# Attention heads of a whole transformer layer: where the first six rows of each head are scaled by their softmax sums

### Which function is being tuned?

```python
q = rmsnorm(x @ q_a_w.T, q_a_ln_w) @ q_b_w.T            # 16 heads, 128 plain + 64 rotary columns
kv = rmsnorm(ckv, kv_a_ln_w) @ kv_b_w.T                 # 128 key + 128 value columns per head
scores = jnp.einsum('bhqd,bhkd->bhqk', query, key_s) * SCALE
scores = jnp.where(causal[None, None], scores, -jnp.inf)
probs = jax.nn.softmax(scores.astype(jnp.float32), axis=-1).astype(query.dtype)
attn = jnp.einsum('bhqk,bhkd->bhqd', probs, v)
x = _layernorm(x + attn.transpose(0, 2, 1, 3).reshape(B, S, H * VD) @ o_w.T)
# then: x = _layernorm(x + (silu(x @ gate_w.T * gate_s) * (x @ up_w.T * up_s)) @ down_w.T * down_s)
```

### Which lines change?

For rows 0 to 5 of each head the scaling of `E` by the reciprocal moves from VectorE to ScalarE. ScalarE does it for row r - 1 right after the exponentials of row r, and so ahead of the copy out of `bank[7]` at row 6. VectorE still makes the reciprocals. The transposing DMA of these rows waits for the ScalarE scaling; rows 6 to 15 are as before.

```diff
+SHORT = 6
@@ h_sync
-        e.wait_ge(k.h_norm.h, R + 1)
+        if r < SHORT:
+            e.wait_ge(k.h_anorm.h, SHORT * h + r + 1)
+        else:
+            e.wait_ge(k.h_norm.h, (TC - SHORT) * h + r - SHORT + 1)
@@ h_vector, normalise(R)
         e.wait_ge(k.h_exp.h, G_AT[R + 1])
+        if R >= 4 and (R - 4) % TC < SHORT:
+            e.wait_ge(k.h_anorm.h, SHORT * ((R - 4) // TC) + (R - 4) % TC + 1)
...
         e.wait_ge(k.h_sum.h, k.h_sum.n)
+        if R % TC < SHORT:
+            return
         x = k.E[R % 4][:, 0:(R % TC + 1) * 128]
         k.h_norm.up(e.tensor_scalar_mul(x, x, st[:, s + 6:s + 7]))
@@ h_scalar, behind the exponentials of row r
+        if 0 < r <= SHORT:
+            o = 8 * ((R - 1) % 4)
+            x = k.E[(R - 1) % 4][:, 0:r * 128]
+            e.wait_ge(k.h_sum.h, G_AT[R])
+            k.h_anorm.up(e.activation(x, x, AF.Copy, scale=st[:, o + 6:o + 7]))
```

More of the change, by code:

```diff
@@ L1035, in build_program @@
         k.h_mm, k.h_max, k.h_neg, k.h_exp = sem("h_mm"), sem("h_max"), sem("h_neg"), sem("h_exp")
+        k.h_anorm = sem("h_anorm")
         k.h_sum, k.h_norm, k.h_pv, k.h_oout = sem("h_sum"), sem("h_norm"), sem("h_pv"), sem("h_oout")
```

### What did one profiled run look like?

The page is one execution under the profiler, slowest core; times in us unless marked ns, Lnnn a source line. Parts: engine busy times, 40 slices in busy tenths (PEclk is TensorE's granted clock), DMA queues, the critical chain, the costliest instruction groups (busy, mean ns, idle before and its releaser), DMA issues.

```text
span 3455.7 us, 41242 instructions; the slowest of 8 cores (3405.3 to 3455.7 us)
## 1 busy us (share of the span) xinstructions
PE 3145.2 (91%) x14736; PEld 1433.4 (41%) x14736; DVE 1287.6 (37%) x2258; ACT 631.2 (18%) x1280; POOL 193.2 (6%) x369
## 2 busy tenths in 40 slices
PE   6999998677677766999999999999999999999998
PEld 2444444333333332444444444444444444444443
DVE  2337623777777776353011131112441112211135
ACT  0111101555555544000000000010011100010000
POOL 1000000000000000000000000000000000000000
PEclk9899999999999997999999999999999999999999
DMA  9220221556555666647544555443574445544445
GB/s 169 44 37 6 37 41 28 102 95 107 105 102 101 108 121 115 166 147 116 95 79 74 94 112 90 74 79 65 90 180 78 75 81 104 110 76 77 76 68 150
DMA packets 391990, 317.17 MB, mean 92 GB/s; under 512 B 328880, under 2 KB 339120, under 8 KB 387184
## 3 DMA queue, kind: packets, MB, share of 16 engines
q0 software_dynamic: 52560, 178.90, 31.3%
q1 hardware_dynamic: 336928, 118.85, 16.6%
q10 hardware_dynamic: 2304, 16.78, 1.5%
HBM read 388.22 MB, written 25.17 MB: 120 GB/s over the span
## 4 chain that ended last, share of the span: by engine, by line
PE 80%; DVE 6%; issue 5%; DMA 5%; ACT 3%; DVEq 0%; SPq 0%; ACTq 0%; POOL 0%; POOLq 0%
PE wide L839 26%; PE wide L864 12%; PE bank L839 9%; PE wide L161 7%; PE wide L308 7%; PE wide L684 4%; PE bank L864 4%; DMA PT_odd<-E 3%; ACT E L607 2%; DVE hst L577 2%; PE bank L537 2%; PE wide L496 2%; PE wide L500 2%; PE bank L684 2%; DMA xf<-x_l 1%
## 5 line engine op out<-in xcount | busy, mean ns | idle before, releaser
L839 PE MATMUL wide<-OX,ring 128*128 128x512 bf16 x4224 | 920.2, 379 | 14.0 <-DMA ring<-gate_l 14.0
L839 PEld LDWEIGHTS wide<-OX,ring 128*128 128x128 bf16 x4224 | 413.6, 98 | 513.5 <-issue 16.1
L864 PE MATMUL wide<-ring,hin 128*128 128x512 bf16 x1980 | 437.1, 379 | 0.0
L607 ACT ACTIVATE E<-wide,hst 128x1024 bf16<-128x1024 f32 (+7 forms) x384 | 330.3, 863 | 362.0 <-DVE hst L579 178.6
L906 ACT ACTIVATE mid<-wide,gates_sb 128x512 f32<-128x512 f32 x176 | 120.7, 687 | 1371.1 <-PE wide L839 1370.6
L496 PE MATMUL wide<-K,OX 128*128 128x512 bf16 (+3 forms) x640 | 191.0, 365 | 150.4 <-ACT E L607 149.8
L839 PE MATMUL bank<-OX,ring 128*128 128x512 bf16 x1408 | 311.1, 379 | 0.0
L161 PE MATMUL wide<-xf,w_a 128*128 128x512 bf16 x1088 | 271.9, 418 | 27.4 <-DMA w_a<-wa_l 17.8
L864 PEld LDWEIGHTS wide<-ring,hin 128*128 128x128 bf16 x1980 | 193.7, 98 | 233.6
L939 DVE SCALAR_TENSOR_TENSOR hin<-wide,ups_sb,mid 128x512 bf16<-128x512 f32 x88 | 66.0, 751 | 536.4 <-PE wide L839 536.0
L939 DVE SCALAR_TENSOR_TENSOR hin<-bank,ups_sb,mid 128x512 bf16<-128x512 f32 x88 | 66.1, 751 | 530.7 <-PE bank L839 530.4
(11 more groups left out here) (115 smaller groups left out, 2285.8 us busy)
## 6 DMA issues: line engine op xcount, KB each, us to landing
ring<-gate_l POOLq DMA_DIRECT2D x88, 512.0 KB, 5.2
ring<-up_l POOLq DMA_DIRECT2D x88, 512.0 KB, 5.2
ring<-down_l POOLq DMA_DIRECT2D x75, 512.0 KB, 6.0
xst<-x ACTq DMA_DIRECT2D x16, 1024.0 KB, 5.2
out<-y SPq DMA_DIRECT2D x16, 1024.0 KB, 4.4
w_q<-qb_l POOLq DMA_DIRECT2D x24, 384.0 KB, 5.2
w_a<-wa_l POOLq DMA_DIRECT2D x17, 512.0 KB, 13.8
ow<-ow_l POOLq DMA_DIRECT2D x16, 512.0 KB, 7.7
```

The costliest lines, as they stand in the source:

```text
L607: k.h_exp.up(e.activation(k.E[R % 4][:, c:c + n], k.wide[(G_AT[R] + j) % 3][:, 0:n], AF.Exp, bias=st[:, s + 2:s + 3], accum_out=st[:, s + ...
L839: m = e.matmul(k.bank[b][:], k.ring[n % RING][:, d * 128:(d + 1) * 128], k.OX[:, d * S + c0:d * S + c0 + 512], start=(d == 0), stop=(d == ...
L864: m = e.matmul(k.bank[t][:], k.hin[:, c:c + 128], k.ring[place][:, kk * 512:(kk + 1) * 512], start=(a + kk == 0), stop=(a + kk == HC - 1))
```

### How fast was the old version?

| what | value |
|---|---|
| time before | 3781.23 us, median of 3 runs (3421.07 to 3961.99) |
| the profiled execution's own time | 3457.22 us |
| its span on the slowest core | 3455.7 us (other cores from 3405.3 us) |
| TensorE matmul busy | 3145.2 us, 91% of the span |
| VectorE busy | 1287.6 us, 37% |
| ScalarE busy | 631.2 us, 18% |
| 600 to 1200 us (heads), per 150 us | TensorE 103.9 to 107.4, VectorE 107.7 to 111.1, ScalarE 80.4 to 85.1 us |
| DMA share in the same stretches | 0.55 to 0.62 |

### Faster or slower?

About level: a run takes 0.35% more time than it did.

The changed kernel is slower by a third of a per cent: its time is 1.0035 of the kernel before, 95% interval 1.0019 to 1.0051. On 3430 us that is 12 us (7 to 17). The medians of all runs, 3442.19 us after and 3458.60 us before (12 runs each), can't be set against each other, nor against the 3781.23 us of three runs, because single executions take up to 3886 us after and 3962 us before when the cores of a die are granted less clock; the ratio leaves these out.

The account below looks back on a forecast made before the run. No engine alone was taken as the limit in the heads, but a chain from scores to maximum to exponentials and back. VectorE's relief, -8 us, and ScalarE's delay, +11, gave +3 us, about 3784 us; range 3415 to 3965 us.

Parts of the forecast that it names:

- relief of VectorE: At a head's first rows, scalings of rows 0 and 1 gone ahead of key copies: 0.55 us per head, 8 us faster.
- delay of one ScalarE copy: At row 6, row 5's copy stands ahead of the copy out of bank 7: up to 0.75 us per head, 11 us.
- the later transposes: Transposes of rows 0 to 5 start about a microsecond later, which the four buffers should absorb; no cost in the sum.
- the prediction's way to a slower kernel: All six copies on the chain, 54 us, and exponentials' transpose waits, 73.4 us, a third longer: 3860 us; over 2% slower 0.05.
- The predicted absolute time: Whole kernel: 3784 us, called no change, within 25 us of no effect; chance 0.92 of within 2%.
- in its idle time: ScalarE's six copies per head, 0.3 to 0.8 us each, 3.4 us per head: most fall where ScalarE is idle.

### Why was the prediction wrong, point by point?

The prediction was no change, +3 us, as the sum of a relief of VectorE (-8), a delay of one ScalarE copy (+11), and nothing for the later transposes. Measured was a slowdown of 0.35% (0.19 to 0.51), about 12 us. The cost that was foreseen came, and at the size given; the relief was put too high, and the cost of the later transposes was put at nothing.

**The main cause: row 5's scaling stands ahead of the copy out of bank 7.** ScalarE ran the two in the order of its program: in the trace the copy starts at 925.42 us, behind the scaling that started at 924.59 us. At row 6 TensorE is already waiting for ScalarE to copy the finished product out of `bank[7]`, and the scores of row 8 are queued on TensorE behind the product that needs the bank. The change put a scaling of 922 ns ahead of the copy and so held it back by 0.83 us. The median interval from the first exponentials of row 7 to those of row 8 grew from 2.88 to 3.70 us, 12.2 us over the fifteen heads outside head 14 (11.5 of them in the fourteen heads with that copy), and TensorE's wait for the copy from 12.3 to 23.8 us (mean of the cores). With that copy done first and the rest of the change kept, the interval was 2.88 us again and the time was 0.9998 (0.9982 to 1.0015) of the kernel before; with a lone 768-column ScalarE copy added there to the kernel before, it was 1.0025 (1.0007 to 1.0043) and the interval was again 3.70 us. This term was predicted as 0.75 us per head, 11 us in all, and was right within about a microsecond. The interval from row 9 to row 10, of which the prediction said nothing, grew by 3.1 us over the stage as well, by 2.6 with only the lone copy, and by 0.6 with the copy out of bank 7 first, so most of it is the same cause. By the Trainium skill ("ScalarE: Activation LUTs", section "Rules for kernel authors"), an activation with a per-partition pointer operand for its bias costs about 0.3 us and 0.83 ns per element, which gives an estimate of 0.94 us for 768 columns and 0.41 us for 128; the trace agrees, with 922 and 389 ns (here the pointer operand is the scale).

**The step that failed first: the relief of VectorE.** The prediction took the busy times of the scalings of rows 0 and 1, 254 and 286 ns, as time won ahead of the key copies: 0.55 us per head, 8 us. The timeline of VectorE at the start of a head shows what was won. Before:

```profile
934.57 0.68 DVE L549 TENSOR_TENSOR K<-bank,rc 128x512 bf16<-128x512 f32 x1
935.17 0.41 DVE L573 TENSOR_REDUCE hst<-wide 128x1 f32<-128x256 f32 x1
935.51 0.15 DVE L560 RECIPROCAL hst<-hst 128x1 f32<-128x1 f32 x1
935.76 0.25 DVE L563 TENSOR_SCALAR E<-E,hst 128x128 bf16<-128x128 bf16 x1
935.93 0.55 DVE L573 TENSOR_REDUCE hst<-wide 128x1 f32<-128x384 f32 x1
936.40 0.16 DVE L560 RECIPROCAL hst<-hst 128x1 f32<-128x1 f32 x1
936.67 0.29 DVE L563 TENSOR_SCALAR E<-E,hst 128x256 bf16<-128x256 bf16 x1
936.87 0.68 DVE L549 TENSOR_TENSOR K<-bank,rc 128x512 bf16<-128x512 f32 x1
```

After:

```profile
912.76 0.68 DVE L554 TENSOR_TENSOR K<-bank,rc 128x512 bf16<-128x512 f32 x1
913.36 0.41 DVE L583 TENSOR_REDUCE hst<-wide 128x1 f32<-128x256 f32 x1
913.69 0.15 DVE L568 RECIPROCAL hst<-hst 128x1 f32<-128x1 f32 x1
914.02 0.56 DVE L583 TENSOR_REDUCE hst<-wide 128x1 f32<-128x384 f32 x1 [0.17 <-DVE hst L568]
914.59 0.16 DVE L568 RECIPROCAL hst<-hst 128x1 f32<-128x1 f32 x1
914.93 0.69 DVE L554 TENSOR_TENSOR K<-bank,rc 128x512 bf16<-128x512 f32 x1 [0.17 <-DVE hst L568]
```

From one key copy to the next VectorE took 2.30 us before (936.87 - 934.57) and 2.17 us after (914.93 - 912.76). Two scalings gone won 0.13 us at this head, not 0.55, and the means over heads 1 to 13 of all cores are the same 2.30 and 2.17 us: some 2 us over fifteen heads. The next instruction used to start 0.17 and 0.20 us after a scaling's start, not 0.25 and 0.29; and the code still makes VectorE wait for its own reciprocal, so 0.17 us of idle time now stands where the scaling was (no run took this wait out). Over the stage TensorE's wait for the key copies fell by 2.9 us (60.2 to 57.3), not by 8. With the scalings of rows 0 to 5 left out altogether, and nothing given to ScalarE, the time fell by 0.18% (0.03 to 0.33), 6 us. The interval of this run reaches from 1 to 11 us and does not by itself exclude 8; it also holds what the earlier transposes win. That the relief is smaller rests on the timelines and waits.

**The step put at nothing: the later transposes at head 14.** The prediction said that the four `E` buffers would absorb them. In heads 1 to 13 no interval outside rows 7 and 9 became longer by more than 0.1 us on the mean, so there they did; and the exponentials' waits for transposes, which the prediction's way to a slower kernel had a third longer, fell from 77.4 to 68.4 us over the stage (mean of the cores). In head 14, where six loads of weights of 512 KB are issued among the transposes, ScalarE has one wait of 12 us for a transpose in either kernel (slowest core). In the changed kernel, which issues the transposes of rows 0 to 5 later, it came two rows earlier, and the head went from 60.2 to 64.3 us (mean of the cores). With head 14 alone scaled on VectorE again its rows 5 to 7 went back from 24.0 to 20.9 us and the whole head from 63.8 to 61.8 us (cores 4 to 7), so most of what lengthened it comes from moving this head's own scalings. That the loads are why the delay is not absorbed there was not tested. The time of that kernel, 1.0027 (1.0005 to 1.0048), does not resolve the difference.

**The sum as measured**, by the intervals of the profiled executions: +12.2 us at row 7 and +3.1 us at row 9, +4.1 us in head 14, -4.8 us at rows 1 to 6, -0.5 us elsewhere, +14.0 us in all. How much of the -4.8 us is relief stays open: rows 1 to 6 became 3.5 us shorter with the change kept and the copy out of bank 7 done first, but also 2.9 us shorter with nothing but the lone ScalarE copy, where VectorE had no relief; why was not traced. On the mean of the eight cores they gave 8 us in no kernel. The predicted absolute time, 3784 us, leant on the median of three runs; the measured median, 3442 us, lies within the very wide range, which says nothing about the change.

### What carries over to other kernels?

Work moved to an engine "in its idle time" takes a place in that engine's program, so look at which instruction it will stand ahead of: if another engine already waits for that one (here 14 waits, 12 us), the moved work is paid almost in full (here 0.82 of 0.92 us), while one place later it cost nothing that could be measured. Price removed work by the start of the next instruction and not by its busy time, and look for a wait which it was covering, such as that for a reciprocal just issued. A buffer ring that absorbs a later DMA in most places may not do so everywhere (here it did not in head 14, where bulk loads are issued: 4 us); look at such a place by itself.

### What did the runs show of the hardware that was not expected?

The same in-place scaling of 768 bf16 columns took 922 ns on ScalarE and 421 ns on VectorE; for 128 columns it was 389 and 254 ns. The Trainium skill ("ScalarE: Activation LUTs", section "Rules for kernel authors") advises VectorE for multiplications, up to about three times faster per element in bf16; the trace agrees, since from 128 to 768 columns ScalarE adds 533 ns and VectorE 167 ns, a third of it.
